# One tile of edges to a PSUM bank and to an addition, with unrounded destination blocks, in a graph-attention kernel

## The chip, the core and the metric

The kernel runs on one core of a Trainium2 chip. The metric is the device time of one launch in microseconds (us), as the median of three runs. The core's engines are called as the profile calls them: PE (TensorE, with PEld for its weight loads and PEq for its sequencer), DVE (VectorE, DVEq for its sequencer), ACT (ScalarE), POOL (GpSimd) and SP (SyncE).

## What is computed

A graph-attention layer over 2500 nodes and 80000 edges with 4 heads of 64 features, and behind it a mixture of 8 expert layers. Only the first part matters here:

```python
h = jnp.einsum('nf,hfo->nho', x, W)
scores = jax.nn.leaky_relu(e_s[edge_src] + e_d[edge_dst], NEG_SLOPE)
m = jax.ops.segment_max(scores, edge_dst, num_segments=N)
ex = jnp.exp(scores - m[edge_dst])
denom = jax.ops.segment_sum(ex, edge_dst, num_segments=N)
alpha = ex / jnp.maximum(denom[edge_dst], 1e-09)
msg = alpha[:, :, None] * h[edge_src]
agg = jax.ops.segment_sum(msg, edge_dst, num_segments=N)
```

The edges come sorted by destination. For each edge the row of h of its source (256 values and 4 score terms) is fetched, weighed, and added to the row of its destination.

## The kernel before

**Tiles, batches, phases.** The edges are cut into tiles of 128, one edge to a partition. The 2500 destinations stand in 20 blocks of 128, and no tile may add into two blocks, so a tile in which a block ends is taken twice, once for each block. Before, the number of tiles of each block is also rounded up to an even number, which gives room for 664 tiles (`NT`). Eight tiles are a batch (83 batches), four batches a phase of 32 tiles. There are 21 phases, numbered 0 to 20; the last one (20) holds 24 tiles, that is batches 80 to 82.

**What happens to a tile.** POOL gathers its 128 rows with one indirect DMA (line L529) into `ring`. Once all tiles of a phase f have landed, DVE works out their weights in `weights(f)`, a chain of some thirty small instructions that starts with the transpose in L1129, the only place where DVE waits for gathers. ACT makes a 128x128 one-hot matrix of the destinations of each tile (L827, L832). DVE multiplies the eight tiles of a batch by their weights in `weigh(n)` (L1194, L1195). PE multiplies one-hot matrix and weighed rows in `batch(n)` (L642): two tiles of one block are summed in one PSUM bank by two matmuls (each is two instructions in the profile), and six banks go round. DVE adds each bank to the block's rows of `acc` in `flush(n)` (L1107), four additions a batch, and reads the four block numbers of a batch into registers ahead of them (TENSOR_LOAD of `blk_i`, L349). It waits for each addition before the next.

**Signals.** PE counts `batch_done` up behind each batch. DVE's `flush(n)` waits for it, ACT's one-hot matrices wait for the batch four earlier, and the gathers of a batch for the batch ten earlier. PE waits for `flushed` before it writes a bank again. A factor for destinations that go on from one phase to the next is made by PE (L631) and applied by DVE in `rescale(f)` (L1180 to L1185).

**The order on DVE** is written by hand. In each phase it is:

```python
                weigh(n)
                if f:
                    flush(n - 2)
                weigh(n + 1)
                if f:
                    flush(n - 1)
                    rescale(f)
                gates(f + 1)
                weigh(n + 2)
                flush(n)
                if f < NPH - 2:
                    weights(f + 1)
                weigh(n + 3)
```

and then `factor`, `flush(n + 1)` and `turn` (the transposed weights go to PSUM, L1175), with n = 4f. So four flushes and four weighings fall between two `weights`. Behind phase 19 the loop's end flushes batches 78 and 79, runs `weights(20)`, and then weighs and flushes the batches of phase 20 one by one. Only then does DVE divide by the denominators (L1251), and the rest of the program, the expert layers, follows from there.

Of the kernel before, what the change touches and what calls it, by code (L numbers as in the profile page):

```python
# [37 lines left out]
def gat_moe_kernel(nc, x, src, dst, gnn_w, a_src, a_dst, gamma, beta, wr, br, w1, b1, w2, b2, out):  # L38
    fp32, bf16, i32 = mybir.dt.float32, mybir.dt.bfloat16, mybir.dt.int32
    ALU = mybir.AluOpType  # L40
# [4 lines left out]

    N, F = x.shape
    H, _, FO = gnn_w.shape
    HF = H * FO
    KF = F // P
# [5 lines left out]
    NB = (N + P - 1) // P  # L55
    LASTB = N - (NB - 1) * P
    CHUNKS = E // P
    G = (CHUNKS + 2 * NB - 1) // 2
    NT = 2 * G
    PH = 32  # L60
    NPH = (NT + PH - 1) // PH
    TG = (NPH * PH + P - 1) // P
    TABT = TG * P
    RING = 128
    AHEAD = 80
    SUB = P // PH
    KINDS = 3
    BT = 8
    GB = BT // 2
    NBAT = NT // BT  # L70
    PB = PH // BT
    assert NT % BT == 0 and CHUNKS * P == E and RING % PH == 0 and H * PH == P
    MW = HF + H
    NE, _, HID = w1.shape
    FC = HID // P
    BS = 256
# [21 lines left out]
    with ctx:  # L98
        def sb(name, shape, dt=fp32):
            return ctx.enter_context(nc.sbuf_tensor(name, shape, dt))  # L100

        def sem(name):
            return ctx.enter_context(nc.semaphore(name))
# [5 lines left out]
        ring = sb("ring", [P, RING, MW])  # L109
# [3 lines left out]
        def early(width, dt=fp32):  # L113

            a = ring_flat[:, used[0]:used[0] + width]
            used[0] += width
            return a if dt == fp32 else a.bitcast(dt)
# [29 lines left out]
        start = early(NB + 1)  # L147
# [1 line left out]
        qbi = early(1, i32)  # L149
        diagS = early(NB + 1)  # L150
        S_r, lo_c, hi_c, nt, T2, off = (early(NB + 1) for _ in range(6))
        S_i, lo_i, hi_i, nt_i = (early(NB + 1, i32) for _ in range(4))
        d_off, full = early(NB), early(NB)
        tile_id, blk_of, chunk, pad, d_sub, key = (early(TG) for _ in range(6))
        chunk_i = early(TG, i32)
# [15 lines left out]
        OHB = 4  # L171
        shared = sb("shared", [P, OHB * BT * P])
        dst_oh = shared[:, 0:OHB * BT * P].rearrange("p (u t d) -> p u t d", u=OHB, t=BT)
        rows = shared[0:1, 0:2 * TABT].rearrange("p (n t) -> p n t", n=2)
        acc = sb("acc", [P, NB, MW])
# [22 lines left out]
        assert at_links[0] <= 2400 and NE * F <= 2400  # L198
        mF, mB = sb("mF", [PH, 1]), sb("mB", [PH, 1])
        d_first = sb("d_first", [1, NPH])  # L200
        blk_i = sb("blk_i", [1, G], i32)
        old, fm, fm1 = sb("old", [1, H]), sb("fm", [1, H]), sb("fm1", [1, H])
        oh_row = sb("oh_row", [1, P])

# [110 lines left out]
            sem(n) for n in ("gap_made", "fac_made", "oh_row_ready", "b2_in"))  # L315
        z_ready, ex_ready = sem("z_ready"), sem("ex_ready")
        squared, oh_made = sem("squared"), sem("oh_made")
        weighed, batch_done, flushed = sem("weighed"), sem("batch_done"), sem("flushed")
        soft = bank[6]
        sums = [bank[i] for i in range(6)]  # L320
        exP = bank[7][:, 0:2 * P].rearrange("p (u e) -> p u e", u=2)
        NSUM = len(sums)
# [24 lines left out]
        def numbers(engine, table, first, count, lo, hi):  # L347

            return nc.values_load_multi_w_load_instructions(  # L349
                table[0:1, first:first + count], engines=[engine], min_val=lo, max_val=hi,  # L350
                skip_runtime_bounds_check_because="counts of a path that is bounded by its construction")[1]
# [129 lines left out]
        def _(pool):  # L481
# [43 lines left out]
            pool.wait_ge(chain_put, 48)  # L525
            for t in range(NT):
                if t % BT == 0 and t >= AHEAD:
# [38 lines left out]
        def _(pe):  # L566
# [42 lines left out]
            for i in range(NB // 2):  # L609
# [3 lines left out]
                if i == START_AT:  # L613
# [3 lines left out]
                              stop=True).then_inc(next_done, 1)  # L617
# [15 lines left out]
            def batch(n):  # L633
                pe.wait_ge(weighed, n + 1)
                pe.wait_ge(oh_made, n + 1)
                for g in range(GB):
                    G_at = n * GB + g
                    if G_at >= NSUM:
                        pe.wait_ge(flushed, G_at - NSUM + 1)
                    for r in range(2):  # L640
                        t = n * BT + 2 * g + r
                        pe.matmul(sums[G_at % NSUM][:, 0:MW], dst_oh[:, n % OHB, 2 * g + r, :],  # L642
                                  ring[:, t % RING, :], start=(r == 0), stop=(r == 1))
                pe.drain().then_inc(batch_done, 1)  # L644

            pe.wait_ge(consts_in, 16 * 5)
# [3 lines left out]
            for n, w in enumerate((wr_g, wr_b)):  # L650
                for k in range(KF):
                    last = pe.matmul(bank[7][:, n * NE:(n + 1) * NE], ones[:, :], w[:, k, :],
                                     start=(k == 0), stop=(k == KF - 1))
# [3 lines left out]
            for f in range(NPH - 1):  # L657
                n = f * PB
# [41 lines left out]
            for i in range(PAIRS):  # L700
                if i % CH == 0:
# [3 lines left out]
                                 start=(i == 0), stop=(i == PAIRS - 1))  # L705
# [237 lines left out]
        def _(v):  # L943
            c = Chain(v, s_dve)
# [41 lines left out]
            c.link(v.tensor_tensor(full, S_r[:, 1:NB + 1], S_r[:, 0:NB], ALU.is_gt))  # L986
            c.link(v.tensor_tensor(nt[:, 0:NB], hi_c[:, 1:NB + 1], lo_c[:, 0:NB], ALU.subtract))
            c.link(v.scalar_tensor_tensor(nt[:, 0:NB], nt[:, 0:NB], 1.0, full, ALU.add, ALU.mult))
            c.link(v.tensor_scalar(nt_i[:, 0:NB], nt[:, 0:NB], 1.0, None, ALU.add))
            c.link(v.tensor_scalar(hi_i[:, 0:NB], nt_i[:, 0:NB], 1, None, ALU.arith_shift_right))  # L990
            c.link(v.tensor_copy(nt[:, 0:NB], hi_i[:, 0:NB]))
            c.link(v.tensor_scalar(nt[:, 0:NB], nt[:, 0:NB], 2.0, None, ALU.mult))
            c.link(v.memset(T2[:, 0:1], 0.0))
            c.link(v.tensor_tensor_scan(T2[:, 1:NB + 1], ones[:, 0:NB], nt[:, 0:NB], 0.0, ALU.mult, ALU.add))
            c.link(v.tensor_tensor(off, lo_c, T2, ALU.subtract))
# [98 lines left out]
            v.nop().then_inc(early_over, 1)  # L1094

            v.wait_ge(rows_in, 16)
            beta_pairs = rows[:, 0, 0:NT].rearrange("a (g r) -> a g r", r=2)[:, :, 0]
            c.link(v.tensor_scalar(blk_i[:, :], beta_pairs, float(NB - 1), None, ALU.min))
            v.tensor_copy(d_first[:, :], rows[:, 1, 0:NPH * PH].rearrange("a (f t) -> a f t", t=PH)[:, :, 0])\
             .then_inc(rows_read, 1)  # L1100

            def flush(n):
                blks = numbers(mybir.EngineType.DVE, blk_i, n * GB, GB, 0, NB - 1)
                v.wait_ge(batch_done, n + 1)
                for g in range(GB):
                    a = acc[:, bass.ds(blks[g], 1), :].rearrange("p b w -> p (b w)")
                    v.tensor_tensor(a, a, sums[(n * GB + g) % NSUM][:, 0:MW], ALU.add).then_inc(flushed, 1)  # L1107
                    v.wait_ge(flushed, n * GB + g + 1)

            def gates(f):  # L1110

# [11 lines left out]
            def weights(f):  # L1123

                rs, rs_back, at = RS_all[:, f, 0:P], RS_all[:, f, 1:P + 1][:, ::-1], f * PH % RING
                tiles = min(PH, NT - f * PH)
                v.wait_ge(gathered[f % len(gathered)], 16 * (PH * (f // len(gathered)) + tiles))
# [48 lines left out]

            def rescale(f):

                blk = numbers(mybir.EngineType.DVE, blk_i, f * PH // 2, 1, 0, NB - 1)[0]
                v.tensor_scalar(fac[:, :], soft[:, 0:H], 1.0, None, ALU.add).then_inc(fac_used, 1)  # L1180
                v.wait_ge(fac_used, f)
                num = acc[:, bass.ds(blk, 1), 0:HF].rearrange("p b (h o) -> p (b h) o", h=H)
                den = acc[:, bass.ds(blk, 1), HF:MW].rearrange("p b h -> p (b h)")
                v.tensor_tensor(num, num, fac[:, :].unsqueeze(2).broadcast_to([P, H, FO]), ALU.mult)
                c.link(v.tensor_tensor(den, den, fac[:, :], ALU.mult))  # L1185
# [30 lines left out]
            for f in range(NPH - 1):  # L1216
                n = f * PB
# [242 lines left out]
            for b in range(NB):  # L1460
                row = x1[:, b, :]
                if b % OUT_SET == 0:
                    n, times = b // OUT_SET, 2 if b + OUT_SET == NB else 1
# [29 lines left out]
```

## Time and profile before

| | |
|---|---|
| median of three runs | 1260.1 us (1258.73 to 1260.49) |
| profiled execution, its own time | 1258.97 us |
| its span, first to last instruction | 1257.1 us |
| POOL busy | 785.3 us (62%) |
| DVE busy | 729.2 us (58%) |
| PE busy | 659.1 us (52%) |
| ACT busy | 410.1 us (33%) |
| mean granted TensorE clock | 0.76 of full speed |

The stage of gathers runs from 81.7 to 913.7 us, the additions end at 956.4 us, and the last 300 us are the expert layers. The shares are means over these stages, each of which has its own limit.

### The profile page before, as it was taken

Reading aid. Unit: us, or ns where it says so; the run is one execution under the profiler, and the core shown is the slowest. Engines: PE = TensorE matmul, PEld = TensorE weight load, DVE = VectorE, ACT = ScalarE, POOL = GpSimd, SP = SyncE. Lnnn points to the kernel's source line nnn. Section 1 sums busy time; section 2 is a strip of 40 time slices with the busy share of each in tenths; the row PEclk is TensorE's granted clock in tenths of the full one; section 3 lists DMA queues with packets and bytes.
Section 4 is the critical chain, followed back from the end, with each engine's and each line's share of the span. In section 5 each row is a group of like instructions: output and inputs, shape, how many; then the busy total and the mean of one; then the engine's idle time right before and its main releaser. Section 6 shows DMA issues by size and latency. Waiting matters only on the chain.

```text
span 1257.1 us, 10981 instructions
## 1 busy us (share of the span) xinstructions
PE 659.1 (52%) x2658; PEld 524.0 (42%) x2658; DVE 729.2 (58%) x1782; ACT 410.1 (33%) x1035; POOL 785.3 (62%) x835
## 2 busy tenths in 40 slices
PE   0720342464335643455435543365457459999990
PEld 0520232343224432244323432244336448888880
DVE  6611476568655766558665676557687843333325
ACT  3640242244423443144322443234431412222210
POOL 5477777777777777777777777777700025555540
PEclk9965766777767767786678866787677569999995
DMA  8564434444444434444344444443490212222227
GB/s 280 187 96 109 109 107 110 109 110 110 107 110 110 110 106 110 110 111 110 106 111 109 110 107 109 109 110 106 115 361 32 84 33 68 71 72 75 68 59 253
DMA packets 79451, 143.95 MB, mean 115 GB/s; under 512 B 22337, under 2 KB 50467, under 8 KB 79267
## 3 DMA queue, kind: packets, MB, share of 16 engines
q0 software_dynamic: 39664, 110.31, 31.8%
q1 hardware_dynamic: 37147, 30.44, 8.0%
q10 hardware_dynamic: 2584, 2.56, 0.6%
q8 instruction: 22, 0.36, 0.1%
q14 instruction: 34, 0.28, 0.1%
HBM read 126.48 MB, written 17.40 MB: 114 GB/s over the span
## 4 chain that ended last, share of the span: by engine, by line
POOL 49%; PE 18%; issue 18%; DVE 7%; DMA 3%; ACT 1%; PEldq 1%; PEld 1%; SPq 0%; DVEq 0%; POOLq 0%
POOL ring L529 48%; PE psum L729 8%; PE psum L743 7%; DMA ring<-in_x 2%; PEldq L644 1%; PE psum L717 1%; PEld psum L642 1%; PE psum L684 1%; DVE acc L1466 1%; PE psum L592 1%; DVE acc L1467 1%; PE psum L675 1%; ACT ring L883 1%; DVE ring L1016 1%; DVE acc L1107 0%
## 5 line engine op out<-in xcount | busy, mean ns | idle before, releaser
L529 POOL DMA_INDIRECT ring<-h_tab,srcP x664 | 631.0, 950 | 202.3 <-issue 202.3
L642 PE MATMUL psum<-ring,shared 128*128 128x260 f32 x1328 | 387.1, 448 | 449.9 <-DVE acc L1107 391.5
L642 PEld LDWEIGHTS psum<-ring,shared 128*128 128x128 f32 x1328 | 284.1, 222 | 539.4 <-DVE acc L1107 407.5
L827 ACT ACTIVATE shared<-iota_f,Dcol 128x128 f32<-128x128 f32 x664 | 202.0, 386 | 32.8 <-PEq L644 32.8
L1194 DVE TENSOR_TENSOR ring<-ring,psum 128x2048 f32<-128x2048 f32 x83 | 189.8, 2287 | 2.8
L845 ACT ACTIVATE Ex<-Z 128x128 f32<-128x128 f32 x21 | 6.5, 309 | 519.2 <-DVE Z L1161 519.2
L1107 DVE TENSOR_TENSOR acc<-acc,psum 128x260 f32 x332 | 140.1, 422 | 59.2 <-PEq L644 23.6
L1129 DVE STREAM_TRANSPOSE TB<-ring 128x128 f32<-128x128 f32 x21 | 8.5, 403 | 225.9 <-DMA ring<-h_tab,srcP 225.9
L540 POOL DMA_INDIRECT ring<-z_tab,ring x54 | 52.5, 973 | 118.5 <-DVEq L1405 102.3
L549 POOL DMA_INDIRECT ys_tab<-shared,ring x54 | 54.3, 1005 | 87.8 <-DVE shared L1425 79.6
L729 PE MATMUL psum<-ring 128*128 128x256 f32 x432 | 99.8, 385 | 0.0
L743 PE MATMUL psum<-ring,RS_all 128*128 x432 | 97.5, 379 | 0.0
L832 ACT ACTIVATE shared<-shared,ones 128x1024 f32<-128x1024 f32 x83 | 95.3, 1148 | 2.7
L916 ACT ACTIVATE RS_all<-psum,tail_consts 128x256 f32<-128x256 f32 x108 | 45.3, 471 | 143.6 <-PE psum L729 143.6
L729 PEld LDWEIGHTS psum<-ring 128*128 128x128 f32 x432 | 83.7, 194 | 11.8
L743 PEld LDWEIGHTS psum<-ring,RS_all 128*128 128x128 f32 x432 | 80.1, 190 | 9.9
L1425 DVE TENSOR_TENSOR shared<-psum,links 128x512 f32<-128x512 f32 x27 | 18.7, 692 | 74.6 <-PE psum L743 74.6
L1417 DVE TENSOR_SCALAR ring<-psum,tail_consts 128x256 f32<-128x256 f32 x54 | 26.8, 538 | 53.3 <-PE psum L717 53.3
L516 POOL DMA_INDIRECT ed_tab<-e_node,spos x20 | 19.6, 978 | 18.5 <-DVE spos L1060 12.7
L1409 DVE COPY ring<-ring 128x1024 f32 x27 | 19.3, 715 | 15.8 <-issue 10.2
L501 POOL DMA_INDIRECT ring<-in_dst,ring x20 | 19.0, 948 | 10.5 <-issue 5.8
L717 PE MATMUL psum<-ident,ring 128*128 128x128 f32 x108 | 17.2, 284 | 8.1 <-DMA ring<-z_tab,ring 8.1
(287 smaller groups left out, 610.1 us busy)
## 6 DMA issues: line engine op xcount, KB each, us to landing
ring<-h_tab,srcP POOLq DMA_INDIRECT x664, 2.8
ring<-in_L_ffn_W SPq DMA_DIRECT2D x16, 512.0 KB, 10.7
h_tab<-ring SPq DMA_DIRECT2D x10, 260.0 KB, 2.6
ring<-in_x SPq DMA_DIRECT2D x1, 2432.0 KB
z_tab<-ring SPq DMA_DIRECT2D x2, 1024.0 KB, 4.4
ring<-ys_tab SPq DMA_DIRECT2D x4, 512.0 KB, 9.0
ring<-ys_tab ACTq DMA_DIRECT2D x4, 512.0 KB, 9.6
out<-acc SPq DMA_DIRECT2D x4, 512.0 KB
```

Of the source, the lines that this page charges most:

```text
L529: pool.indirect_dma_start(out=ring[:, t % RING, :], out_offset=None, in_=h_tab, in_offset=bass.IndirectOffsetOnAxis(ap=srcP[:, t:t + 1], a ...
L540: pool.indirect_dma_start(out=xs_in[:, u, m, :], out_offset=None, in_=z_tab, in_offset=bass.IndirectOffsetOnAxis(ap=node_ix[:, BM * j + m: ...
L549: pool.indirect_dma_start(out=ys_tab, out_offset=bass.IndirectOffsetOnAxis(ap=dest_ix[:, BM * j + m:BM * j + m + 1], axis=0), in_=y_out[:, ...
L642: pe.matmul(sums[G_at % NSUM][:, 0:MW], dst_oh[:, n % OHB, 2 * g + r, :], ring[:, t % RING, :], start=(r == 0), stop=(r == 1))
L717: last = pe.transpose(bank[u][:, k * BS + m * P:k * BS + (m + 1) * P], xs_in[:, j % XB, m, k * P:(k + 1) * P], ident[:, :])
L729: last = pe.matmul(bank[2 + 2 * u + c // 2][:, c % 2 * BS:(c % 2 + 1) * BS], w1_now[:, u, k, c * P:(c + 1) * P], xsT[:, u, k, :], start=(k ...
L743: last = pe.matmul(bank[6 + u][:, m * F:(m + 1) * F], hT[:, u, c, m * P:(m + 1) * P], w2_all[:, bass.ds(e, 1), c, :].rearrange("p e f -> p ...
L827: last = act.activation(dst_oh[:, n % OHB, k, :], iota_f[:, :], ACT.Square, scale=-1.0, bias=Dcol[:, t:t + 1])
L832: act.activation(batch, batch, ACT.Relu, scale=-1.0, bias=ones[:, 0:1]).then_inc(oh_made, 1)
L916: act.activation(hT[:, u, c, :], bank[2 + 2 * u + c // 2][:, c % 2 * BS:(c % 2 + 1) * BS], ACT.Gelu, bias=b1_T[:, bass.ds(e * FC + c, 1)]) ...
L1107: v.tensor_tensor(a, a, sums[(n * GB + g) % NSUM][:, 0:MW], ALU.add).then_inc(flushed, 1)
L1194: v.tensor_tensor(msg, msg, ex.unsqueeze(3).broadcast_to([P, BT, H, FO]), ALU.mult)
```

## The change

The rounding of each block to an even number of tiles is left out; room for 648 tiles remains (81 batches, and phase 20 has 8 tiles, batch 80 alone). Two neighbouring tiles can now belong to different blocks, so each tile has a bank of its own and an addition of its own. PE signals behind four tiles (`half_done`) and again behind eight (`batch_done`), and DVE's flush works in two halves, each with its own read of four block numbers.

```diff
-    G = (CHUNKS + 2 * NB - 1) // 2
-    NT = 2 * G
+    BT = 8
+    NT = (CHUNKS + NB - 1 + BT - 1) // BT * BT
...
             def batch(n):
                 pe.wait_ge(weighed, n + 1)
                 pe.wait_ge(oh_made, n + 1)
-                for g in range(GB):
-                    G_at = n * GB + g
-                    if G_at >= NSUM:
-                        pe.wait_ge(flushed, G_at - NSUM + 1)
-                    for r in range(2):
-                        t = n * BT + 2 * g + r
-                        pe.matmul(sums[G_at % NSUM][:, 0:MW], dst_oh[:, n % OHB, 2 * g + r, :],
-                                  ring[:, t % RING, :], start=(r == 0), stop=(r == 1))
+                for k in range(BT):
+                    t = n * BT + k
+                    if t >= NSUM:
+                        pe.wait_ge(flushed, t - NSUM + 1)
+                    pe.matmul(sums[t % NSUM][:, 0:MW], dst_oh[:, n % OHB, k, :], ring[:, t % RING, :],
+                              start=True, stop=True)
+                    if k + 1 == HT:
+                        pe.drain().then_inc(half_done, 1)
                 pe.drain().then_inc(batch_done, 1)
...
-            c.link(v.tensor_scalar(nt_i[:, 0:NB], nt[:, 0:NB], 1.0, None, ALU.add))
-            c.link(v.tensor_scalar(hi_i[:, 0:NB], nt_i[:, 0:NB], 1, None, ALU.arith_shift_right))
-            c.link(v.tensor_copy(nt[:, 0:NB], hi_i[:, 0:NB]))
-            c.link(v.tensor_scalar(nt[:, 0:NB], nt[:, 0:NB], 2.0, None, ALU.mult))
...
-            beta_pairs = rows[:, 0, 0:NT].rearrange("a (g r) -> a g r", r=2)[:, :, 0]
-            c.link(v.tensor_scalar(blk_i[:, :], beta_pairs, float(NB - 1), None, ALU.min))
+            c.link(v.tensor_scalar(blk_i[:, :], rows[:, 0, 0:NT], float(NB - 1), None, ALU.min))
...
             def flush(n):
-                blks = numbers(mybir.EngineType.DVE, blk_i, n * GB, GB, 0, NB - 1)
-                v.wait_ge(batch_done, n + 1)
-                for g in range(GB):
-                    a = acc[:, bass.ds(blks[g], 1), :].rearrange("p b w -> p (b w)")
-                    v.tensor_tensor(a, a, sums[(n * GB + g) % NSUM][:, 0:MW], ALU.add).then_inc(flushed, 1)
-                    v.wait_ge(flushed, n * GB + g + 1)
+                for half, done in enumerate((half_done, batch_done)):
+                    first = n * BT + half * HT
+                    blks = numbers(mybir.EngineType.DVE, blk_i, first, HT, 0, NB - 1)
+                    v.wait_ge(done, n + 1)
+                    for k in range(HT):
+                        a = acc[:, bass.ds(blks[k], 1), :].rearrange("p b w -> p (b w)")
+                        v.tensor_tensor(a, a, sums[(first + k) % NSUM][:, 0:MW], ALU.add).then_inc(flushed, 1)
+                        v.wait_ge(flushed, first + k + 1)
```

The line numbers of the changed kernel lie one lower up to the rounding and four lower behind it. On DVE, this is `flush(n)` between `weigh(n + 2)` and `weights(f + 1)` before; ISA rows are instructions of the sequencer that carry a wait, and the row of the wait for `flushed` stands between any two additions.

```order
L1195 COPY ring<-psum 128x8x4
L349 TENSOR_LOAD blk_i
L1107 ISA [waits batch_done]
L1107 TENSOR_TENSOR acc<-acc,psum 128x260
L1107 ISA [waits flushed]
...
L1129 STREAM_TRANSPOSE TB<-ring 128x128 [waits gathered2,flushed]
```

The same place of the changed kernel:

```order
L1191 COPY ring<-psum 128x8x4
L348 TENSOR_LOAD blk_i
L1103 ISA [waits half_done]
L1103 TENSOR_TENSOR acc<-acc,psum 128x260
L1103 ISA [waits flushed]
...
L348 TENSOR_LOAD blk_i [waits flushed]
L1103 ISA [waits batch_done]
...
L1125 STREAM_TRANSPOSE TB<-ring 128x128 [waits gathered2,flushed]
```

Eight additions stand where four stood, and the second read of block numbers stands behind the wait for the fourth addition, where the first one stands behind a long multiplication.

## Rows read from the trace of the kernel before

**Rows 1.** The page: chain that ended last by line, and costliest group.

```profile
POOL ring L529 48%; PE psum L729 8%; PE psum L743 7%; DMA ring<-in_x 2%; PEldq L644 1%; PE psum L717 1%; PEld psum L642 1%; PE psum L684 1%; DVE acc L1466 1%; PE psum L592 1%; DVE acc L1467 1%; PE psum L675 1%; ACT ring L883 1%; DVE ring L1016 1%; DVE acc L1107 0%
...
L529 POOL DMA_INDIRECT ring<-h_tab,srcP x664 | 631.0, 950 | 202.3 <-issue 202.3
```

**Rows 2.** Line L529: count, ns min/median/max, first and last start in us.

```profile
L529 POOL DMA_INDIRECT ring<-h_tab,srcP x664: 942/946/1100, 81.7 to 913.7; - x166
```

**Rows 3.** DVE's waits from 120 to 880 us: total us, times, longest.

```profile
DVE TB L1129 <- DMA ring<-h_tab,srcP: 215.2, 19, 28.1
DVE acc L1107 <- PEq L644: 15.1, 9, 2.0
```

**Rows 4.** DVE's timeline: start, us, instruction, [idle before, releaser]; waits of phases.

```profile
123.40 0.40 DVE L1129 STREAM_TRANSPOSE TB<-ring 128x128 f32<-128x128 f32 x1 [28.11 <-DMA ring<-h_tab,srcP]
...
565.20 0.41 DVE L1129 STREAM_TRANSPOSE TB<-ring 128x128 f32<-128x128 f32 x1 [10.72 <-DMA ring<-h_tab,srcP]
...
587.23 2.13 DVE L1107 TENSOR_TENSOR acc<-acc,psum 128x260 f32 x4 [1.55 <-PEq L644]
...
605.37 0.40 DVE L1129 STREAM_TRANSPOSE TB<-ring 128x128 f32<-128x128 f32 x1 [9.11 <-DMA ring<-h_tab,srcP]
```

**Rows 5.** DVE's timeline, two flushes, a weighing between them, and rescale.

```profile
862.04 2.12 DVE L1107 TENSOR_TENSOR acc<-acc,psum 128x260 f32 x4
864.19 2.29 DVE L1194 TENSOR_TENSOR ring<-ring,psum 128x2048 f32<-128x2048 f32 x1
...
866.50 2.11 DVE L1107 TENSOR_TENSOR acc<-acc,psum 128x260 f32 x4
869.01 0.16 DVE L1180 TENSOR_SCALAR fac<-psum 128x4 f32<-128x4 f32 x1 [0.41 <-DVE acc L1107]
```

**Rows 6.** Line L349, the reads of block numbers.

```profile
L349 DVEq TENSOR_LOAD <-blk_i x103: 318/342/611, 138.2 to 952.3; - x103
```

**Rows 7.** DVE's timeline from the last full wait to the last addition.

```profile
886.33 0.40 DVE L1129 STREAM_TRANSPOSE TB<-ring 128x128 f32<-128x128 f32 x1 [10.74 <-DMA ring<-h_tab,srcP]
...
897.45 2.11 DVE L1107 TENSOR_TENSOR acc<-acc,psum 128x260 f32 x4
...
908.22 2.13 DVE L1107 TENSOR_TENSOR acc<-acc,psum 128x260 f32 x4 [1.42 <-PEq L644]
...
922.32 2.13 DVE L1107 TENSOR_TENSOR acc<-acc,psum 128x260 f32 x4 [0.54 <-PEq L644]
926.29 2.12 DVE L1107 TENSOR_TENSOR acc<-acc,psum 128x260 f32 x4 [1.85 <-PEq L644]
928.45 0.40 DVE L1129 STREAM_TRANSPOSE TB<-ring 128x128 f32<-128x128 f32 x1
...
940.58 2.29 DVE L1194 TENSOR_TENSOR ring<-ring,psum 128x2048 f32<-128x2048 f32 x1
...
945.71 2.13 DVE L1107 TENSOR_TENSOR acc<-acc,psum 128x260 f32 x4 [2.74 <-PEq L644]
...
956.41 0.20 DVE L1251 TENSOR_SCALAR ring<-acc 128x80 f32<-128x80 f32 x1
```

**Rows 8.** PE's timeline, matmuls of tiles; two instructions are one tile.

```profile
870.04 1.99 PE L642 MATMUL psum<-ring,shared 128*128 128x260 f32 x8 [0.23 <-issue]
...
897.91 3.83 PE L642 MATMUL psum<-ring,shared 128*128 128x260 f32 x8 [19.73 <-DVE acc L1107]
...
939.89 5.65 PE L642 MATMUL psum<-ring,shared 128*128 128x260 f32 x16 [2.07 <-DVE ring L1195]
```

**Rows 9.** One phase: us; busy PE, PEld, DVE, ACT, POOL; PEclk is the granted clock.

```profile
core 0: us, PE busy (x) PEld busy (x) DVE busy (x) ACT busy (x) POOL busy (x), PEclk, DMA share, GB/s
...
565.24:605.39 40.15, 19.80 (x66) 14.62 (x66) 26.39 (x66) 14.83 (x39) 30.40 (x33) 0.71 0.41 109
```

**Rows 10.** DVE's timeline at the start, from the first rounding link on.

```profile
16.44 0.18 DVE L989 TENSOR_SCALAR ring<-ring 128x20 int32<-128x20 f32 x1
...
17.50 0.06 DVE L993 MEMSET ring<- 128x1 f32 x1
...
26.49 6.63 DVE L1016 BATCH_NORM_STATS2 ring<-ring 128x6 f32<-128x256 f32 x20 [5.92 <-DMA ring<-in_x]
```

More of the change, by code:

```diff
@@ L67, in gat_moe_kernel @@
     KINDS = 3
-    BT = 8
-    GB = BT // 2
+    HT = BT // 2
     NBAT = NT // BT
@@ L151, in gat_moe_kernel @@
         S_r, lo_c, hi_c, nt, T2, off = (early(NB + 1) for _ in range(6))
-        S_i, lo_i, hi_i, nt_i = (early(NB + 1, i32) for _ in range(4))
+        S_i, lo_i, hi_i = (early(NB + 1, i32) for _ in range(3))
         d_off, full = early(NB), early(NB)
@@ L200, in gat_moe_kernel @@
         d_first = sb("d_first", [1, NPH])
-        blk_i = sb("blk_i", [1, G], i32)
+        blk_i = sb("blk_i", [1, NT], i32)
         old, fm, fm1 = sb("old", [1, H]), sb("fm", [1, H]), sb("fm1", [1, H])
@@ L317, in gat_moe_kernel @@
         squared, oh_made = sem("squared"), sem("oh_made")
-        weighed, batch_done, flushed = sem("weighed"), sem("batch_done"), sem("flushed")
+        weighed, half_done, batch_done, flushed = (sem(n) for n in ("weighed", "half_done", "batch_done", "flushed"))
         soft = bank[6]
@@ L1177, in rescale @@
             def rescale(f):
-                blk = numbers(mybir.EngineType.DVE, blk_i, f * PH // 2, 1, 0, NB - 1)[0]
+                blk = numbers(mybir.EngineType.DVE, blk_i, f * PH, 1, 0, NB - 1)[0]
                 v.tensor_scalar(fac[:, :], soft[:, 0:H], 1.0, None, ALU.add).then_inc(fac_used, 1)
```

## The prediction

> **What bounds the kernel now.** I read the chain of waits first. Almost half of it is line L529, the gathers on POOL, and the group of costliest instructions says that POOL never waits there for another engine: all its idle time is "issue" [rows 1]. From the first to the last of the 664 gathers there are (913.7 - 81.7) / 663 = 1.255 us to a gather [rows 2], so a phase of 32 tiles takes 40.16 us.
>
> Next I asked how far DVE is from being the bound. Its waits say that L1129, the first instruction of `weights`, waits for gathers in 19 phases [rows 3]. The timeline gives the size of it: after a long first wait the spare time is 10.7 us in an undisturbed phase, and 9.1 where DVE had already waited 1.55 us for PE [rows 4]. So DVE needs some 29.4 us of work in each phase of 40.16, and that is the number the change plays against.
>
> The last thing to read is the end. The last time that DVE waits for gathers is at 886.33; `weights(20)` at 928.45 has no wait in front of it at all [rows 7]. By then POOL had issued its last gather 15 us earlier [rows 2]. Behind phase 19's gathers the end of the loop is therefore DVE's own work: 42.12 us to `weights(20)`, and 27.96 from there to the last addition's end at 956.41, which starts everything behind the loop.
>
> **The change, part by part.** *Sixteen gathers fewer* are 16 x 1.255 = 20.1 us of POOL. But they fall out of phase 20 alone. Phase 19 still ends with tile 640, so DVE's last full wait still ends at 886.33. What POOL saves is time in which DVE is late anyway: worth nothing, as long as DVE comes late to `weights(20)`.
>
> *Four more additions a batch.* Four additions take 2.12 us [rows 5]; the space between two of them is in that. *A second read of block numbers.* The first read of a flush is hidden behind the multiplication of the weighing, since the next weighing starts 2.15 us after the flush and the flush 2.31 after the weighing [rows 5], with no gap for a read of 0.34 [rows 6]. The second stands behind a wait for the fourth addition and is not hidden. Two rows bound it. Between a flush and `rescale`, where one number is read in the open, DVE idles 0.41 [rows 5]. Between two flushes with nothing between them, where four numbers are read, it idles 0.54; the profile puts that down to PE [rows 7], which may have been ready just before. I take 0.54, since it is the row with four numbers, and keep 0.41 as the lower end. A flush thus grows by 0.54 + 2.12 = 2.66 us (2.53 at least).
>
> *In a phase* there are four flushes: 4 x 2.66 = 10.64 us against 10.7 of spare time. This is a draw: the wait in L1129 all but vanishes, POOL stays the pace at 40.16, and whatever else DVE loses in a phase is lost for good.
>
> *PE's new waits.* With six banks and one tile to a bank, PE can hold six tiles of a batch; the seventh waits for the first addition of the same batch's flush. PE runs at two speeds: four tiles (eight instructions) take 1.99 us when it is warm and 3.83 after a pause of 19.7 [rows 8], 0.5 and 0.96 a tile. It starts 0.46 after a flush begins (897.45 to 897.91), and DVE goes on 0.17 after PE ends (945.54 to 945.71) [rows 7, 8]. So tiles 7 and 8 are signalled 0.46 + 2 x 0.5 + 0.17 = 1.6 us after the flush began, or 2.55 at the low speed. DVE wants them at 2.66. Both are hidden. The next batch's first four tiles follow after 0.23 for the signal [rows 8]; at the low speed they are done at 0.46 + 1.92 + 0.23 + 3.83 + 0.17 = 6.6 us, and DVE comes back at 4.8 (the longer flush) + 2.3 (a weighing) = 7.1. Hidden again. Only a second batch in a row at the low speed is late: its tiles 5 to 8 need 3.83 us more, and DVE waits about 0.9.
>
> *Hidden or free.* The four dropped links at the start last 1.06 us (16.44 to 17.50), but DVE waits 5.92 us for x soon after [rows 10]: nothing. The list of block numbers doubles in length; it is read in one instruction ahead of the 28.11 us wait for phase 0 [rows 4]: nothing. The one-hot matrices and the gathers wait for `batch_done`, which now comes with the flush and not before it; the next need for either lies two or more batches later, over 14 us.
>
> *The end, summed.* Between 886.33 and 928.45 stand seven flushes (batches 73 to 79; four of their starts are in [rows 7], the others follow from the order on DVE): + 7 x 2.66 = 18.6. The wait of 1.42 for PE goes, since PE now follows the flush, and that of 1.85 shrinks to the open read of 0.54, so - 2.7. `weights(20)` starts 42.12 + 18.6 - 2.7 = 58.0 after the last full wait, at 944.3 instead of 928.45. From there, batches 81 and 82 are gone. DVE is through with `rescale` 12.1 us later (940.58 is where weighing 81 began) and waits for four tiles: PE began 0.7 before that, and is slow after its pause, 3.83 + 0.17 after 939.89 on the old clock, that is 943.9 [rows 7, 8]. Then 2.12 + 0.54 + 2.15 = 4.8, so 948.7 instead of 956.41: - 7.7. The loop ends 18.6 - 2.7 - 7.7 = 8.2 us later. Against the profiled execution's own 1258.97 us that is 1267.2; this execution stands 1.1 under the median of the runs, so 1268 for the median. With the read at 0.41 it is about 1 less, with some tenths of a microsecond lost per phase over 18 phases up to 6 more: 1265 to 1274.
>
> **The rivals.** *A lag that adds up.* DVE's waits for PE were 15.1 us in 9 phases [rows 3] and cost nothing in front of a wait of 9 us. With no spare time they would count. If those 9 waits stay, each phase that has one loses 1.68 - 0.06 = 1.6, in all 14.6: 1283. Against it: the hand count above hides them.
>
> *PE stays slow.* The mean granted clock of a phase is 0.71 [rows 9], a mixture of full speed (2.4 GHz) and half (1.2 GHz); PE works at the low one after its pause and comes up under dense work. After the change it is fed by single additions. A batch at the low speed costs 8 x 0.96 + 2 x 0.23 = 8.1 us, DVE's weighing and flush 7.1. If PE stays slow throughout, the two later batches behind each `weights` lose 1.0 each, 2 x 18 = 36 us: 1304. For it: more and shorter pauses. Against it: at the low speed PE would be busy without a break, and dense work is what brought the clock up before (5.65 us for eight tiles right after a pause [rows 8] is already above the low speed). The Trainium skill's page "TensorE: Matmul & The Clock Gate", section "A second HAM failure mode: psum-queue depth-cycling", speaks for this rival: a kernel that cycled through PSUM banks paused so often between groups of matmuls that its clock went down and up again. No row here shows single tiles fed by single additions.
>
> *The end follows the gathers* (faster). If DVE reached `weights(20)` with a wait in front of it, the 20.1 us would come off: 1239. It decides once a batch's flush grows by less than (7.7 + 2.7) / 7 = 1.5 us; then the end comes earlier than before. Against it: four additions alone are 2.12. The skill's "Perfetto Trace Analysis", section "Identifying the Most-Contended Engine", says to optimize the engine with the highest occupancy first, and that is POOL; by that rule this rival would win. The 886.33 and 928.45 rows say why I don't follow it.
>
> *Nothing changes.* This needs the gain and the loss at the end to cancel, with flushes growing by about 1.5 us; rows speak against it as above.
>
> **Chances and range.** The sum as forecast 0.62 (1268, its own range 1264 to 1274); the lag 0.20 (1283); PE slow 0.09 (1304); the end follows the gathers 0.05 (1239); nothing 0.04. A measurement of this kernel can tell about 0.2%, 2.5 us, from no change. So faster 0.05, same 0.04, slower 0.91. The range that holds 8 in 10 takes in the sum and the lag: 1262 to 1287.
>
> **What would show it.** In the profile after: 648 gathers at the same 1.255, the last near 894; 648 additions; an idle time of about 0.5 in front of the second half of a flush; L1129's wait (now L1125) down from 10.7 to under 1 us in phases 2 to 18; the last `weights` near 944 and the last addition near 965. A wait for gathers that stays at several us would prove the price of a flush wrong; starts of `weights` that drift apart by more than 40.2 us prove the lag; four tiles at 3.8 us throughout prove the slow PE; a wait for gathers ahead of the last `weights` proves the third rival.

## The result, and the profile of the changed kernel

The changed kernel takes 1273.16 us (median of 6 runs, 1270.59 to 1274.31) against 1258.98 (6 runs) for the kernel before: a ratio of 1.0109 [1.0096, 1.0122], slower by 14 us. The forecast was 1268, with 1264 to 1274 as the range of the sum. The profiled execution has a span of 1270.3 us, 13.2 more than before.

The chain that ended last, on the page of the changed kernel, by engine and by line, with POOL's group of gathers and DVE's of additions:

```profile
DVE 40%; issue 19%; PE 18%; PEldq 6%; POOL 5%; DVEq 4%; DMA 3%; PEld 3%; ACT 1%; SPq 0%; POOLq 0%
DVE acc L1103 16%; PE psum L728 7%; PE psum L742 7%; POOL ring L528 5%; PEldq L642 3%; PEld psum L639 3%; PEldq L643 2%; DVEq L1103 2%; DVEq L348 2%; DVE ring L1190 2%; DMA ring<-in_x 1%; DVE links L1133 1%; DVE C L1143 1%; DVE ring L1191 1%; PE psum L716 1%
...
L528 POOL DMA_INDIRECT ring<-h_tab,srcP x648 | 616.3, 951 | 197.4 <-issue 196.8
...
L1103 DVE TENSOR_TENSOR acc<-acc,psum 128x260 f32 x648 | 274.2, 423 | 119.4 <-DVE acc L1103 24.1
```

Against [rows 1] the chain has moved from POOL (48% to 5%) to DVE. A gather still takes 951 ns, and there are 16 fewer. The DVE's waits from 120 to 880 us (total us, times, longest):

```profile
DVE TB L1125 <- DMA ring<-h_tab,srcP: 46.1, 2, 28.1
DVE acc L1103 <- PEq L643: 21.1, 35, 0.6
DVE acc L1103 <- DVE acc L1103: 19.3, 36, 0.6
...
DVE acc L1180 <- DVE fac L1176: 5.7, 17, 0.4
```

The wait for gathers, 19 times in [rows 3], is there twice, in the first two phases. From then on DVE is the pace. None of the new waits is over 0.62 us. They stand in the middle of a flush, where the second read is in the open; 27 of the 71 are at 0.61 or 0.62 and end, by the profile, with PE. The last row is one that the prediction did not have.

DVE's timeline, one phase (its four flushes, each in two halves), then `weights(20)` and the end of the loop:

```profile
203.98 0.40 DVE L1125 STREAM_TRANSPOSE TB<-ring 128x128 f32<-128x128 f32 x1
...
851.94 0.40 DVE L1125 STREAM_TRANSPOSE TB<-ring 128x128 f32<-128x128 f32 x1
...
862.90 2.11 DVE L1103 TENSOR_TENSOR acc<-acc,psum 128x260 f32 x4
865.63 2.13 DVE L1103 TENSOR_TENSOR acc<-acc,psum 128x260 f32 x4 [0.62 <-PEq L643]
...
870.46 2.11 DVE L1103 TENSOR_TENSOR acc<-acc,psum 128x260 f32 x4
873.11 2.13 DVE L1103 TENSOR_TENSOR acc<-acc,psum 128x260 f32 x4 [0.54 <-DVE acc L1103]
...
882.76 0.16 DVE L1176 TENSOR_SCALAR fac<-psum 128x4 f32<-128x4 f32 x1 [0.41 <-DVE acc L1103]
883.26 0.43 DVE L1180 TENSOR_TENSOR acc<-acc,fac 128x256 f32 x1 [0.34 <-DVE fac L1176]
...
892.31 0.40 DVE L1125 STREAM_TRANSPOSE TB<-ring 128x128 f32<-128x128 f32 x1
...
950.56 0.40 DVE L1125 STREAM_TRANSPOSE TB<-ring 128x128 f32<-128x128 f32 x1
...
965.84 2.13 DVE L1103 TENSOR_TENSOR acc<-acc,psum 128x260 f32 x4 [3.04 <-PEq L642]
...
970.66 0.20 DVE L1247 TENSOR_SCALAR ring<-acc 128x80 f32<-128x80 f32 x1
```

The starts of `weights` from phase 2 (203.98) to phase 19 (892.31) are 40.49 us apart, where gathers alone give 40.16. With that the whole difference can be read off against [rows 7]:

| stretch | before | after | change | predicted |
|---|---|---|---|---|
| start of `weights(19)` | 886.33 | 892.31 | +5.98 | 0 (to 6) |
| from there to `weights(20)` | 42.12 | 58.25 | +16.13 | +15.9 |
| from there to the last addition's end | 27.96 | 20.10 | -7.86 | -7.7 |
| last addition's end | 956.41 | 970.66 | +14.25 | +8.2 |

The expert layers behind it are 1.05 us shorter in this execution, which makes the 13.2 of the span.

### The profile page after: what moved, and what is told of

The parts are those of the page before. It is cut to its first block, busy times and chain, and to the rows that moved or that the text cites. A ratio compares the mean times of both kernels' runs of the same rounds, so it can differ in the third digit from the quotient of the medians.

```text
span 1270.3 us, 11663 instructions
## 1 busy us (share of the span) xinstructions
PE 737.8 (58%) x2626; PEld 523.1 (41%) x2626; DVE 857.8 (68%) x2090; ACT 407.0 (32%) x1017; POOL 770.8 (61%) x819
## 4 chain that ended last, share of the span: by engine, by line
DVE 40%; issue 19%; PE 18%; PEldq 6%; POOL 5%; DVEq 4%; DMA 3%; PEld 3%; ACT 1%; SPq 0%; POOLq 0%
DVE acc L1103 16%; PE psum L728 7%; PE psum L742 7%; POOL ring L528 5%; PEldq L642 3%; PEld psum L639 3%; PEldq L643 2%; DVEq L1103 2%; DVEq L348 2%; DVE ring L1190 2%; DMA ring<-in_x 1%; DVE links L1133 1%; DVE C L1143 1%; DVE ring L1191 1%; PE psum L716 1%
## 5 line engine op out<-in xcount | busy, mean ns | idle before, releaser
L528 POOL DMA_INDIRECT ring<-h_tab,srcP x648 | 616.3, 951 | 197.4 <-issue 196.8
L639 PE MATMUL psum<-ring,shared 128*128 128x260 f32 x1296 | 468.2, 506 | 383.9 <-DVE acc L1103 319.7
L1103 DVE TENSOR_TENSOR acc<-acc,psum 128x260 f32 x648 | 274.2, 423 | 119.4 <-DVE acc L1103 24.1
L826 ACT ACTIVATE shared<-iota_f,Dcol 128x128 f32<-128x128 f32 x648 | 197.7, 387 | 166.4 <-PEq L643 166.4
L1190 DVE TENSOR_TENSOR ring<-ring,psum 128x2048 f32<-128x2048 f32 x81 | 185.3, 2287 | 2.8
```

The costliest lines, as they stand in the source:

```text
L528: pool.indirect_dma_start(out=ring[:, t % RING, :], out_offset=None, in_=h_tab, in_offset=bass.IndirectOffsetOnAxis(ap=srcP[:, t:t + 1], a ...
L639: pe.matmul(sums[t % NSUM][:, 0:MW], dst_oh[:, n % OHB, k, :], ring[:, t % RING, :], start=True, stop=True)
L826: last = act.activation(dst_oh[:, n % OHB, k, :], iota_f[:, :], ACT.Square, scale=-1.0, bias=Dcol[:, t:t + 1])
L1103: v.tensor_tensor(a, a, sums[(first + k) % NSUM][:, 0:MW], ALU.add).then_inc(flushed, 1)
L1190: v.tensor_tensor(msg, msg, ex.unsqueeze(3).broadcast_to([P, BT, H, FO]), ALU.mult)
```

## The experiments

Ratios are to the kernel before, with a 95% interval. The theory is that of the prediction: the flush grows by 2.66 us, this uses up DVE's spare time, and the end of the loop is DVE's own work, which fewer gathers do not shorten.

**The two halves apart.** The kernel before with 648 unrounded tiles and still two tiles to a bank:

```diff
-    G = (CHUNKS + 2 * NB - 1) // 2
-    NT = 2 * G
+    BT = 8
+    NT = (CHUNKS + NB - 1 + BT - 1) // BT * BT
+    G = NT // 2
...
-            c.link(v.tensor_scalar(nt_i[:, 0:NB], nt[:, 0:NB], 1.0, None, ALU.add))
...
```

> The kernel before with 648 tiles and unrounded blocks, but still two tiles to a bank and four additions a batch; a pair that crosses a block's end is added wholly to the first tile's block, so a few destinations get wrong sums. My theory (the end of the loop is the vector engine's own work behind phase 19; the 16 gathers are worth nothing by themselves): weights(20) starts at the same 928 us, and only batches 81 and 82 are gone, so the additions end at about 948 instead of 956.4: 8.5 us less, ratio 0.993. Rival (the end follows the gathers): 20 us less, ratio 0.984, with a wait for gathers ahead of the last weights.

Measured: 1249.64 us, 0.9924 [0.9909, 0.9939], as the theory had it. DVE's timeline:

```profile
910.16 0.16 DVE L1176 TENSOR_SCALAR fac<-psum 128x4 f32<-128x4 f32 x1 [0.41 <-DVE acc L1103]
910.47 0.42 DVE L1180 TENSOR_TENSOR acc<-acc,fac 128x256 f32 x1
...
928.17 0.40 DVE L1125 STREAM_TRANSPOSE TB<-ring 128x128 f32<-128x128 f32 x1
945.57 2.12 DVE L1103 TENSOR_TENSOR acc<-acc,psum 128x260 f32 x4 [5.31 <-PEq L644]
947.73 0.20 DVE L1247 TENSOR_SCALAR ring<-acc 128x80 f32<-128x80 f32 x1
```

`weights(20)` stands where it stood before (928.45), though its last gather started 21 us earlier (892.43 against 913.7). Sixteen gathers fewer bring nothing; two batches fewer to weigh, multiply and add bring 8.7 us (956.41 to 947.73).

The other half is the changed kernel with the rounding put back, 664 tiles:

```diff
-    NT = (CHUNKS + NB - 1 + BT - 1) // BT * BT
+    NT = (CHUNKS + 2 * NB - 1) // 2 * 2
...
+            c.link(v.tensor_scalar(nt_i[:, 0:NB], nt[:, 0:NB], 1.0, None, ALU.add))
+            c.link(v.tensor_scalar(hi_i[:, 0:NB], nt_i[:, 0:NB], 1, None, ALU.arith_shift_right))
+            c.link(v.tensor_copy(nt[:, 0:NB], hi_i[:, 0:NB]))
+            c.link(v.tensor_scalar(nt[:, 0:NB], nt[:, 0:NB], 2.0, None, ALU.mult))
```

> The changed kernel with the rounding to even tiles put back: 664 tiles, one to a bank and to an addition, three batches in phase 20. My theory: the same lag of 0.33 us a phase (6 us at weights(19)), the same seven dearer flushes (16 us to weights(20)), and two more dear batches in the tail (about 5 us against the tail before): 27 us more than before, ratio 1.021, with weights(20) at about 950 as in the changed kernel. Rival (gathers count one for one): 16 x 1.255 = 20 us above the changed kernel, 34 above before, ratio 1.027.

Measured: 1281.74 us, 1.0175 [1.0159, 1.0190], some 4 us under the theory's forecast and 11 under the rival's. What is missing is the lag: `weights(19)` starts at 888.93 here, 2.6 late and not 6.0. DVE's timeline has the reason:

```profile
879.72 0.16 DVE L1180 TENSOR_SCALAR fac<-psum 128x4 f32<-128x4 f32 x1 [0.41 <-DVE acc L1107]
880.02 0.42 DVE L1184 TENSOR_TENSOR acc<-acc,fac 128x256 f32 x1
...
888.93 0.41 DVE L1129 STREAM_TRANSPOSE TB<-ring 128x128 f32<-128x128 f32 x1
...
946.97 0.40 DVE L1129 STREAM_TRANSPOSE TB<-ring 128x128 f32<-128x128 f32 x1
...
980.02 0.20 DVE L1251 TENSOR_SCALAR ring<-acc 128x80 f32<-128x80 f32 x1
```

The second instruction of `rescale` starts 0.30 us after the first; in the changed kernel it is 0.50 (882.76 to 883.26), in each phase from 1 to 19.

The two halves nearly add up, +22.8 and -9.3 us (of the medians to 1258.98) against the +14.2 of the change, but that is luck. Up to `weights(19)` they give +2.6 and -1.2, where the change has +6.0. Behind `weights(20)` they give +5.1 and -8.4, where the change has -7.9, because a batch that falls away saves more where a batch costs more. The two differences, some 4.5 us each, cancel.

**Where that 0.20 comes from.** The same instructions stand there in the same order. What differs is that four links lie ahead of them at the start of the program, and the number of tiles. So the changed kernel got four small instructions in their place, which set to zero an element that is set to zero anyway, and nothing else:

```diff
+            for _ in range(4):
+                c.link(v.memset(T2[:, 0:1], 0.0))
             c.link(v.memset(T2[:, 0:1], 0.0))
```

> The changed kernel with four empty instructions on DVE at the start, where the four links of the rounding stood (they lie ahead of DVE's wait for x and cost nothing there); all that follows is moved in DVE's program by four instructions and is otherwise the same. Open is why the second instruction of rescale starts 0.34 us after the first in the changed kernel and with one read, and 0.14 before, with the rounding put back and with the reads ahead. If the position in the program sets it, the 0.34 may become 0.14 in the 17 phases, and the time falls by about 0.2 x 17 = 3.4 us, a ratio to the kernel before of 1.008. If the order of the instructions around it sets it, it stays at 0.34 and the ratio at 1.011.

Measured: 1269.46 us, 1.0076 [1.0059, 1.0093]: the first of the two. DVE's timeline:

```profile
203.53 0.40 DVE L1127 STREAM_TRANSPOSE TB<-ring 128x128 f32<-128x128 f32 x1
...
405.93 0.41 DVE L1127 STREAM_TRANSPOSE TB<-ring 128x128 f32<-128x128 f32 x1 [1.44 <-DMA ring<-h_tab,srcP]
...
446.50 0.41 DVE L1127 STREAM_TRANSPOSE TB<-ring 128x128 f32<-128x128 f32 x1
...
879.76 0.16 DVE L1178 TENSOR_SCALAR fac<-psum 128x4 f32<-128x4 f32 x1 [0.41 <-DVE acc L1105]
880.06 0.43 DVE L1182 TENSOR_TENSOR acc<-acc,fac 128x256 f32 x1
...
886.82 2.12 DVE L1105 TENSOR_TENSOR acc<-acc,psum 128x260 f32 x4 [0.53 <-PEq L643]
888.98 0.41 DVE L1127 STREAM_TRANSPOSE TB<-ring 128x128 f32<-128x128 f32 x1
```

The gap is 0.30 again, in all phases. Over all 17 phases a phase is 40.32, but in one of them DVE waited 1.44 us for a gather (405.93); the eleven from 446.50 on take 40.23 each. Against 40.49 that is 0.26, of which the gap is 0.20. The 0.07 that are left over the gathers' 40.16 fit the waits of 0.62 for PE, of which this run has 27 as well. The lack of the four instructions is not enough to make the gap: the kernel before with 648 tiles lacks them too, and has 0.30 (910.16 to 910.47). Whether it is the position in the program or something else that the four change, no run here tells apart.

**The price of the reads.** All eight block numbers in one read:

```diff
+                blks = numbers(mybir.EngineType.DVE, blk_i, n * BT, BT, 0, NB - 1)
                 for half, done in enumerate((half_done, batch_done)):
                     first = n * BT + half * HT
-                    blks = numbers(mybir.EngineType.DVE, blk_i, first, HT, 0, NB - 1)
```

> The changed kernel with the eight block numbers of a flush read at once, ahead of its first half. My theory (the vector engine's own time is the bound): the open read of 0.54 us shrinks to the usual 0.14 between additions in the two flushes of a phase that don't wait for the tensor engine; the other two stay at 0.62. A phase falls from 40.49 to the gathers' 40.16, the lag of 6 us goes, and the end gains some 2 us: about 8 us less than the changed kernel, ratio 1.005 to before. Rival (a slow tensor engine sets the pace): no change, ratio 1.011, the waits of 0.54 turn into waits for the tensor engine.

Measured: 1265.09 us, 1.0052 [1.0038, 1.0065]. DVE's timeline:

```profile
860.41 2.12 DVE L1103 TENSOR_TENSOR acc<-acc,psum 128x260 f32 x4 [0.69 <-PEq L643]
...
881.62 4.38 DVE L1103 TENSOR_TENSOR acc<-acc,psum 128x260 f32 x8
886.73 0.41 DVE L1125 STREAM_TRANSPOSE TB<-ring 128x128 f32<-128x128 f32 x1 [0.73 <-DMA ring<-h_tab,srcP]
...
963.13 0.20 DVE L1247 TENSOR_SCALAR ring<-acc 128x80 f32<-128x80 f32 x1
```

Where PE is in time, eight additions run through; the wait for gathers is back, and the lag is gone (886.73 against 886.33), so the second read's price was real. In other flushes (860.41) the second half waits 0.69 with no read there: in these PE's wait stands beneath the read, as was expected. What is left, 956.41 to 963.13, is the end alone.

Then the block number of `rescale` read ahead of the flush in front of it, and both edits together:

```diff
                 if f:
+                    blk = block_of(f)
                     flush(n - 1)
-                    rescale(f)
+                    rescale(f, blk)
```

> The changed kernel with the one block number of rescale read ahead of the flush in front of it. My theory (a phase is a draw within half a microsecond): 0.41 and the new 0.2 in rescale go, a phase falls below 40.16, the lag of 6 us at weights(19) goes and 0.6 more at the end: 6.5 us less than the changed kernel, ratio 1.006 to before. Rival (the lag comes from the tensor engine's pace): the time freed in rescale turns into a wait for half_done or batch_done, no change, ratio 1.011.

> The changed kernel with the eight block numbers of a flush read at once and the one of rescale read ahead. My theory: with either of them the phases already run at the gathers' pace, so the two gains don't add up; beyond the kernel with one read for eight only the 0.6 us of the last rescale behind the last full wait can go: ratio 1.0045 to before, 1264.5 us. Rival (each saved read counts in each phase): 6 us below the better of the two, ratio 1.000.

Measured: 1268.51 us, 1.0080 [1.0066, 1.0093], and with both 1266.34, 1.0052 [1.0039, 1.0066]. The two gains do not add, as was expected: either one brings DVE back in front of the gathers, and time saved beyond that is waited away. But the first falls short of its forecast (1.006), and both together lie 1.3 us above the run with one read, where 0.6 below was forecast. DVE's timeline of the first, from the multiplication in `rescale` to `weights(19)`, and a gather on POOL beside the former:

```profile
878.15 0.43 DVE L1182 TENSOR_TENSOR acc<-acc,fac 128x256 f32 x1
...
887.63 0.40 DVE L1125 STREAM_TRANSPOSE TB<-ring 128x128 f32<-128x128 f32 x1 [0.63 <-DMA ring<-h_tab,srcP]
```

```profile
878.24 1.15 POOL L528 DMA_INDIRECT ring<-h_tab,srcP  x1 [0.30 <-issue]
```

It waits for gathers and still comes 1.3 us later than before: the gathers are slower, 954 ns in the mean here and with both edits. The trace of the first shows which. 34 gathers took 1.00 us or more, 22 in the kernel before, and each of them overlaps a DVE instruction with two inputs in SBUF and none in PSUM, such as those of `rescale` and `gates`; of the 472 that overlap none of these, none took over 0.99. What such instructions do to a gather is measured by itself in the next experiments.

**The spare time itself.** The prediction read 10.7 us of spare time off one wait. To test it, work was added to the kernel before, behind the third flush of 18 phases:

```diff
                 flush(n)
+                if f < NPH - 3:
+                    for _ in range(16):
+                        c.link(v.tensor_tensor(extra[:, 0, :], extra[:, 1, :], extra[:, 1, :], ALU.add))
```

> The kernel before with 16 added vector instructions of 512 elements (about 0.6 us each with their waits, some 10 us, on data that nobody reads) behind the third flush of phases 0 to 17, none at the end. My theory (in a phase the vector engine has 10.7 us to spare, and the change's loss in phases is only what goes beyond it): the wait for gathers falls to about 1 us or less and the time stays within 0.2% of before, plus at most 2 us from phases in which the tensor engine is waited for. Rival (whatever lengthens the vector engine's work lengthens the kernel in proportion): more than 100 us.

Measured: 1286.07 us, 1.0206 [1.0190, 1.0221]. The expectation failed. One reason is that the work was too long (11.59 us for the sixteen); the other stands in the rows of POOL. So the test was made again in two forms, both shorter than the spare time: 12 of the same additions, and 16 with 256 elements of which one operand lies in PSUM:

```diff
+                        c.link(v.tensor_tensor(extra[:, 0, 0:2 * P].rearrange("p (u e) -> p u e", u=2),
+                                              extra[:, 1, 0:2 * P].rearrange("p (u e) -> p u e", u=2),
+                                              exP[:, 0:1, :].broadcast_to([P, 2, P]), ALU.add))
```

> The kernel before with 12 additions of 512 elements, all operands in SBUF, behind the third flush of phases 0 to 17. They take 12 x 0.724 = 8.7 us (16 took 11.59), under the 10.7 of spare time. If the spare time were all that counts, the wait in L1129 would shrink to about 2 us and the time stay within 0.2%. The theory now: the gathers that run beside these additions take 1.15 instead of 0.95 us. In 8.7 us there are some 6 gathers, so a phase grows by about 6 x 0.2 = 1.2 us, in all some 18 x 1.0 to 1.2 = 18 to 22 us: a ratio of 1.014 to 1.017, with the wait for gathers at 2 to 4 us in each phase, so that DVE is not the bound.

> The same with 16 additions of 256 elements of which one operand lies in PSUM, as in the flush; at 0.53 us to one (2.12 for four) they take about 8.5 us. The theory: additions with an operand in PSUM leave the gathers at 0.95, so the work lies in the spare time, the wait in L1129 shrinks to about 2 us, and the time stays within 0.2% of the kernel before. The rival: any work of DVE slows the gathers, and the ratio comes out as in the run with all operands in SBUF, about 1.015.

Measured: 1276.29 us, 1.0129 [1.0096, 1.0162], with SBUF operands, and 1258.80 us, 0.9999 [0.9988, 1.0010], with a PSUM operand. DVE's timeline of the latter:

```profile
514.15 7.24 DVE L1232 TENSOR_TENSOR extra<-extra,psum 128x256 f32<-128x256 f32 x16
524.74 0.40 DVE L1130 STREAM_TRANSPOSE TB<-ring 128x128 f32<-128x128 f32 x1 [3.35 <-DMA ring<-h_tab,srcP]
```

7.24 us of work in each of 18 phases cost nothing, and the wait went from 10.7 to 3.35: as far as 7.24 us test it, the spare time is what the wait says it is. DVE's timeline with SBUF operands, and POOL's beside it:

```profile
526.14 8.71 DVE L1232 TENSOR_TENSOR extra<-extra 128x512 f32<-128x512 f32 x12
535.42 0.40 DVE L1130 STREAM_TRANSPOSE TB<-ring 128x128 f32<-128x128 f32 x1 [0.57 <-DMA ring<-h_tab,srcP]
...
906.12 0.40 DVE L1130 STREAM_TRANSPOSE TB<-ring 128x128 f32<-128x128 f32 x1 [10.71 <-DMA ring<-h_tab,srcP]
```

```profile
525.61 0.95 POOL L530 DMA_INDIRECT ring<-h_tab,srcP  x1 [0.30 <-issue]
...
529.43 1.15 POOL L530 DMA_INDIRECT ring<-h_tab,srcP  x1 [0.30 <-issue]
...
533.79 1.15 POOL L530 DMA_INDIRECT ring<-h_tab,srcP  x1 [0.30 <-issue]
535.24 0.95 POOL L530 DMA_INDIRECT ring<-h_tab,srcP  x1 [0.30 <-issue]
```

DVE still waits for gathers here, so it is not the bound; the gathers issued beside the additions take 1.15 us instead of 0.95. All gathers together were busy for 649.7 us, against 631.0 in [rows 1], and that is nearly all of the delay: the last full wait ends 19.8 us later than in [rows 7] (906.12), 1.1 a phase.

**The end.** The kernel before with `weights(20)` moved ahead of the last three flushes of phase 19, into its place in the loop:

```diff
-                if f < NPH - 2:
-                    weights(f + 1)
+                weights(f + 1)
...
+            weigh(last)
             flush(last - 2)
+            if last + 1 < NBAT:
+                weigh(last + 1)
             flush(last - 1)
-            weights(NPH - 1)
```

> The kernel before with weights(20) moved ahead of the last three flushes of phase 19, as in every other phase, and the weighings of phase 20 put between those flushes. My theory (behind 886 us the end of the loop is the vector engine's own work and its waits for the tensor engine, not gathers): the gathers of phase 20 land at about 917, just when the vector engine gets there; its waits for the tensor engine (1.85, 2.74 and 1.97) shrink, and the additions end some 4 us earlier, near 952.5: ratio 0.997. Rival (gathers bind the end): weights(20) waits for gathers instead and nothing is gained, ratio 1.000.

Measured: 1257.15 us, 0.9982 [0.9973, 0.9991]: about 2 us faster than before, where 4 were forecast, and the fastest here that gives each edge to its own destination. DVE's timeline:

```profile
919.53 0.41 DVE L1129 STREAM_TRANSPOSE TB<-ring 128x128 f32<-128x128 f32 x1 [1.62 <-DMA ring<-h_tab,srcP]
...
952.01 2.13 DVE L1107 TENSOR_TENSOR acc<-acc,psum 128x260 f32 x4 [1.85 <-PEq L644]
954.18 0.20 DVE L1248 TENSOR_SCALAR ring<-acc 128x80 f32<-128x80 f32 x1
```

`weights(20)` is 8.9 us earlier, so early that it waits for gathers again, but the additions end only 2.2 us earlier: the same flushes still have to be done. The forecast lacked this new wait of 1.62. The same move in the changed kernel with both reads mended:

> The changed kernel with both reads mended and weights(20) moved ahead in the same way, so that phase 20's early gathers can be used. My theory: the vector engine's work behind 886 us stays longer by seven flushes of four additions; only the wait of 3 us ahead of the last flush and the open reads between flushes go: the additions end near 958.5, 4.5 us below the same kernel without the move, ratio 1.001 to before, and above the kernel before with the same move. Rival (the gathers that are saved can be cashed once the order allows it): 16 x 1.255 = 20 us below the kernel before, ratio 0.985.

Measured: 1264.20 us, 1.0037 [1.0025, 1.0049]. Against 1266.34 without the move it brings 2.1 us, half of the 4.5 forecast. DVE's timeline:

```profile
927.60 0.40 DVE L1125 STREAM_TRANSPOSE TB<-ring 128x128 f32<-128x128 f32 x1
...
962.47 0.20 DVE L1247 TENSOR_SCALAR ring<-acc 128x80 f32<-128x80 f32 x1
```

Again no wait for gathers in front. Two reads of eight block numbers still stand in the open ahead of the last two flushes, 0.79 us each, which the forecast had taken away. With one addition to a tile no order that was tried came under the kernel before.

## Why the prediction came out, and which term was too small

*Gathers do not set the end.* Right, and shown: with 16 gathers less and nothing else in DVE's loop changed, `weights(20)` moved by 0.3 us. The rival that the end follows the gathers falls. So does, here, the rule in the Trainium skill's "Perfetto Trace Analysis", section "Identifying the Most-Contended Engine", by which POOL, the engine with the highest occupancy (62%), would come first: the 8.7 us came from two batches less for PE and DVE in the tail. The condition that the prediction gave this rival was wrong: a flush that grows by less than 1.5 us makes the end earlier, but it does not let the gathers set it, since even with no growth there was no wait in front of `weights(20)`.

*A flush grows by 2.66.* Right where PE is ready: 2.65 from start to start of its halves (870.46 to 873.11). Where it is not, as in the first flush behind `weights`, it is 2.73 (862.90 to 865.63).

*The phase is a draw, and whatever else DVE loses is lost for good.* The mechanism is right, the term was mis-sized. The sum put the lag at nothing, with up to 6 us in the range for "some tenths of a microsecond lost per phase"; it measured 5.98, which is nearly all of the difference between +8.2 and +14.25. Per phase it is 0.33. Of this 0.20 is the late second instruction of `rescale`, shown by the four instructions that take it away; the prediction had no such cause, and that the allowance covered it is luck. Another 0.13 are the 27 halves that wait 0.62 and not 0.54. This is the step on PE's new waits, which said "Both are hidden": it took two tiles at the low speed for 1.92 us, and PE's timeline has 2.10:

```profile
863.36 2.10 PE L639 MATMUL psum<-ring,shared 128*128 128x260 f32 x4 [8.88 <-DVE acc L1103]
```

With 2.10 its own sum gives 0.46 + 2.10 + 0.17 = 2.73, where DVE came at 2.66. Less the 0.06 of spare time that was left, the two make 0.27 of the 0.33; the rest is not explained. A draw to within 0.06 us should not have been entered as zero.

*The range.* The working gives 1265 as its lower end and the chances 1264, while the smaller read takes only about 1 us off 1268. The upper end, which mattered, is 1268 and the 6 us.

*The end.* Right: 58.25 us from `weights(19)` to `weights(20)` where 58.0 was forecast, and 20.10 from there on, where 27.96 - 7.7 = 20.26 was.

*Hidden or free.* The four dropped links were put at nothing. Their own 1.06 us are, but in the changed kernel their lack costs 0.2 us a phase.

*The rival of a lag that adds up* (1283). Its sign was there, starts more than 40.2 us apart, but not its cause: the 1.6 us waits for PE are gone, and what PE still costs is 0.08 over the read, 27 times. At 6.0 instead of 14.6 us the time stays in the range of the sum.

*The rival of a slow PE* (1304). It falls. The windows of one phase of the changed kernel (us; busy PE, PEld, DVE, ACT, POOL; granted clock):

```profile
851.94:892.31 40.37, 24.55 (x67) 15.09 (x67) 33.02 (x81) 15.03 (x39) 30.62 (x33) 0.71 0.40 107
```

The clock is 0.71 of full speed, a mixture of 2.4 and 1.2 GHz as in [rows 9]; PE has more busy time, 24.55 us against 19.80, and but for the waits of 0.62 stays covered by DVE's 33.02. Banks that go round one tile at a time did not bring the clock down, which is what the Trainium skill's "TensorE: Matmul & The Clock Gate", section "A second HAM failure mode: psum-queue depth-cycling", let one fear.

## What to carry to other kernels

Before counting a saving on the busiest engine, look at the last wait for it: if the stage's tail has no wait in front of it, the saving is worth nothing there. A wait of 10.7 us is a budget that other work may use without cost, as 7.24 us of it did here, but a sum that ends within some tenths of the budget, times 18 phases, has to be priced as a loss with its own term. And which operands the added work has matters as much as its length.

## What the runs showed of the hardware that was not expected

**Additions slow the gathers of another engine, by where their operands lie.** While DVE ran additions with all operands in SBUF back to back, a gather issued on POOL took 1.15 us instead of 0.95; with one operand in PSUM it stayed at 0.95, over 288 added additions and over the 648 of the changed kernel (mean 951 ns, 950 before). The two kinds of added work also differ in length (512 and 256 elements), but length is not it: in the kernel before, the 80 gathers that lie wholly within a multiplication of 128x2048 with one operand in PSUM took 0.94 to 0.96 us. The Trainium skill's "SBUF — State Buffer", section "Who interferes with whom", says that VectorE and GpSimd share a port pair, that a VectorE instruction with two SBUF inputs contends there with a GpSimd instruction that reads SBUF, and that one with at most one SBUF input, outside the two-port modes, does not. The runs agree with that division, and put a size to it: a gather beside the additions was 0.20 us longer, where one such addition takes 0.69. Whether the port is the cause, no run here shows.

**Instructions far ahead can change the distance of a pair.** The same pair of instructions is 0.50 us apart from start to start in the changed kernel and 0.30 with four small instructions far ahead of it. That the four take it away is shown, in every phase. By what they do it is open: another kernel without them has 0.30 as well.
